# All four up products in the route's part, and filler products moved and added at PE's waits

**Trace summary.** One profiled execution on the slowest core, in us unless ns is written; L12 is line 12 of the kernel. 1 busy time (PEld: TensorE's weight loads), 2 busy tenths in 40 slices (PEclk: granted clock), 3 DMA queues, 4 the chain that ended last, 5 costly groups with the idle time before them and its releaser, 6 DMA issues. The chain is left out here.

```text
span 338.4 us, 4329 instructions; the slowest of 8 cores (325.8 to 338.4 us)
## 1 busy us (share of the span) xinstructions
PE 279.0 (82%) x1431; PEld 189.2 (56%) x1431; DVE 221.7 (66%) x619; ACT 121.0 (36%) x224; POOL 75.2 (22%) x96
## 2 busy tenths in 40 slices
PE   8966988999968697879799999797888998884950
PEld 3534988999844454545456764454555564442450
DVE  3885452589983988989877654595996561056350
ACT  1570153244421325342544223211125547713400
POOL 2450061334700570000000000048541111102020
PEclk9997985579999659999999999899897999998785
DMA  6877799000000000000000000027767000000001
GB/s 188 209 229 152 202 320 326 23 0 1 2 0 1 0 2 1 0 0 0 2 0 1 0 2 1 0 74 167 160 162 187 3 2 4 1 2 0 0 1 39
DMA packets 15693, 20.83 MB, mean 62 GB/s; under 512 B 3600, under 2 KB 9888, under 8 KB 15664
## 3 DMA queue, kind: packets, MB, share of 16 engines
q1 hardware_dynamic: 14880, 19.37, 21.6%
q10 hardware_dynamic: 784, 1.11, 1.5%
HBM read 13.86 MB, written 0.26 MB: 42 GB/s over the span
## 5 line engine op out<-in xcount | busy, mean ns | idle before, releaser
L90 PE MATMUL bank<-ballast 128*128 128x512 bf16 x158 | 40.9, 412 | 1.4 <-POOL ballast L181 1.4
L841 PE MATMUL bank<-XT_high,own_w_high 128*128 128x512 f32 x64 | 36.4, 569 | 3.2 <-PEq L161 3.2
L903 ACT ACTIVATE own_ffn_silu<-bank 128x512 f32<-128x512 f32 x32 | 18.7, 597 | 47.0 <-PE bank L841 47.0
L851 PE MATMUL bank<-own_ffn_product,own_w_raw 128*128 128x512 f32 x64 | 35.0, 635 | 0.2 <-ACT Z L897 0.2
L1366 DVE TENSOR_REDUCE own_la_latent_peak<-bank 128x1 f32<-128x512 f32 (+3 forms) x44 | 26.8, 638 | 11.4 <-PE bank L1213 10.9
L964 DVE TENSOR_TENSOR own_ffn_product<-own_ffn_silu,bank 128x512 f32<-128x512 f32 x32 | 21.7, 681 | 11.4 <-DVE XB L951 5.7
L1325 ACT ACTIVATE own_la_prob<-bank 128x512 f32<-128x512 f32 (+1 forms) x44 | 23.2, 559 | 16.1 <-PE bank L1235 10.5
L90 PEld LDWEIGHTS bank<-ballast 128*128 128x128 bf16 x158 | 16.5, 106 | 21.4 <-issue 7.2
L841 PE MATMUL bank<-XT_high,own_w_low 128*128 128x512 f32 x64 | 26.6, 416 | 0.0
L841 PE MATMUL bank<-XT_low,own_w_high 128*128 128x512 f32 x64 | 26.4, 413 | 0.0
L1129 POOL TENSOR_TENSOR own_la_parts<-own_la_kr,own_la_parts 128x512 fp32r<-128x512 f32 x2 | 2.5, 1274 | 100.6 <-ACT own_la_parts L1338 100.6
(11 more groups left out here) (326 smaller groups left out, 602.2 us busy)
## 6 DMA issues: line engine op xcount, KB each, us to landing
own_w_raw<-in_ffn_w SPq DMA_DIRECT2D x8, 768.0 KB, 14.2
own_la_stack<-own_la_parts SPq DMA_DIRECT2D x20, 128.0 KB, 2.5
own_la_stack<-Z SPq DMA_DIRECT2D x20, 128.0 KB, 2.4
X<-in_x SPq DMA_DIRECT2D x8, 256.0 KB, 7.1
w_wk<-in_wk SPq DMA_DIRECT2D x1, 512.0 KB, 7.7
w_wqT<-in_wqT SPq DMA_DIRECT2D x1, 512.0 KB, 7.5
w_wv<-in_wv SPq DMA_DIRECT2D x1, 512.0 KB, 6.4
w_wo<-in_wo SPq DMA_DIRECT2D x1, 512.0 KB, 6.7
```

The lines of the kernel that those rows point to most:

```text
L90: self.nc.tensor.matmul(bank[:, :], self.ballast[:, 0:P], self.ballast[:, :], start=True, stop=True)
L841: last = nc.tensor.matmul(o[:, :], matrix[of_weight][:, e, c * P:(c + 1) * P], p.XT_parts[of_token][:, :], start=(i == 0), stop=(i == len( ...
L851: nc.tensor.matmul(bank[Y][:, :], down[:, e, c, :], product[n % RING][:, :], start=(c == 0), stop=(c == FC - 1)).then_inc(S["narrowed"], 1)
L903: a(silu[n % 2][:, :], bank[n % PAIRS_UP * 2][:, :], ACT.Silu).then_inc(S["silued"], 1)
```

**Timings so far.**

| what | value |
|---|---|
| median of 3 runs | 338.76 us (338.28 to 339.68) |
| the profiled execution's own time | 339.95 us |
| span of the slowest core (core 7) in it | 338.4 us |
| spans of the eight cores | 325.8 to 338.4 us |
| granted TensorE clock, mean, core 7 / core 1 | 0.898 / 0.952 |
| PE / VectorE / ScalarE busy on core 7 | 82% / 66% / 36% |
| filler products on core 7 | 158, 40.9 us busy |

**Computes.**

```python
x = x + L0_attn(layernorm(x))    # 16 heads of 64; queries of 512 tokens, keys and values of 8 chunk means
x = x + L0_ffn(layernorm(x))     # 8 experts, F = 512, silu(g) * u; Sinkhorn of 20 iterations over
                                 # all 4096 tokens, then the top 2 of 8
x = x + L1_attn(layernorm(x))    # 16 heads of 8, lifted to 32 latents with rotary embedding, causal softmax
x = L1_ffn(layernorm(x))         # 16 experts of width 32, each takes tokens by route
def _L1_ffn_ref(x, wg, bg, w1, b1, w2, b2, gamma, beta):
    scores = softmax(x @ wg + bg); mask = one_hot(top_k(scores, 2)).sum(-2)
    route = scores * mask / (sum over the batches + 1e-6) * capacity
    _, seq_ids = top_k(route_e, S // 2)                 # 256 tokens of each batch for each expert
    h = gelu(einsum("ebld,edf->eblf", xg, w1) + b1)     # the up products
    out = einsum("eblf,efd->ebld", h, w2) + b2          # the down products
    z = x + scatter_add(out)
    return layernorm(z) * gamma + beta
```

**Patch.**

`UP_EARLY` goes from 2 to 4, so that all four up products with their gelu stand in the route's part (in four banks), and the last part has none. Fillers: 10 more after the last batch's transposes in the front part, 3 before `turn_values`, 6 before the first `turn_attention`; the 26 in the experts' second step become 16 before and 10 behind the plan's guarded total; in the latent part 14 become 22 for group 2, 5 are new for group 3, and 8 are new before the first shifted scores, where the wait for the peaks now comes last; in the route's part 3 are new before the output product; in the last part 12 are new before the count of zeros, 4 stay behind it, and 2 are new before the wait for the chosen experts.

```diff
--- before.py
+++ after.py
@@ -49,7 +49,7 @@
 SPLIT = (("high", "high"), ("high", "low"), ("low", "high"))
 VW = 32
 MIX_STEP = 23
-UP_EARLY = 2
+UP_EARLY = FC
 FIRST_STEP, PACE = 0, (1, 1)
 SPLIT_EARLY = B
 
@@ -232,7 +232,7 @@
                 for t in range(TT):
                     last = nc.tensor.transpose(bank[TURN[b % len(TURN)]][:, t * P:(t + 1) * P], x[:, t, :], p.ident[:, :])
                 last.then_inc(S["turned"], 1)
-                p.keep_running(bank[VALUES], 4)
+                p.keep_running(bank[VALUES], 4 if b < LAST else 14)
             pe.wait_ge(consts_loaded, 16 * len(p.consts))
             nc.tensor.matmul(bank[GATES][:, 0:E0], p.share[:, :], p.gateT[:, :], start=True, stop=True).then_inc(S["gate_summed"], 1)
             pe.wait_ge(keys_loaded, 16 * len(p.weights_k))
@@ -277,6 +277,7 @@
 
             def turn_values():
 
+                p.keep_running(bank[VALUES], 3)
                 pe.wait_ge(S["voT"], 1)
                 for b in range(B):
                     of_batch = w["voT"][:, b].rearrange("p j s -> p (j s)")
@@ -288,6 +289,7 @@
 
                 pe.wait_ge(S["divided"], b + 1)
                 if b == 0:
+                    p.keep_running(bank[OWN_TURN], 6)
                     pe.wait_ge(S["vo"], 1)
                 else:
                     pe.wait_ge(S["attnT"], b)
@@ -864,9 +866,10 @@
             for n in range(STEPS):
                 widen(n)
                 if plan and n == 1:
-                    p.keep_running(bank[Y], 26)
+                    p.keep_running(bank[Y], 16)
                 for i in range(plan.GUARDED if plan and n == 1 else 0):
                     plan.pe_total(pe, i)
+                    p.keep_running(bank[Y], 10)
                 for i in hooks.get(n - 1, ()):
                     plan.pe_total(pe, plan.GUARDED + i)
                 if n >= LAG:
@@ -1202,8 +1205,8 @@
                     banks = score_banks(attends)
                     i, o, nk = (g + 2) % NG, bank[banks[j % len(banks)]], (t + 1) * P
                     if j == 0:
-                        if not attends and g == 2:
-                            p.keep_running(bank[Y], 14)
+                        if not attends and g >= 2:
+                            p.keep_running(bank[Y], 22 if g == 2 else 5)
                         wait_stacked(pe, u + 3)
                     wait(pe, "maxed", N * (u + 3) + max(j - len(banks) + 1, 0))
                     for n, h in enumerate(heads):
@@ -1227,10 +1230,12 @@
                     if j == 0 and g == 0:
                         wait(pe, "q_low", NG)
                         wait(pe, "maxed", N * 3)
+                    before = j - 3 if j >= 3 else last_in(j, SHIFT) - N
+                    wait(pe, "exped", N * u + before + 1 + N)
+                    if j == 0 and g == 0:
+                        p.keep_running(o, 8)
                     if j == 0:
                         wait(pe, "peak_placed", 32 * (u + 1))
-                    before = j - 3 if j >= 3 else last_in(j, SHIFT) - N
-                    wait(pe, "exped", N * u + before + 1 + N)
                     for n, h in enumerate(heads):
                         last = nc.tensor.matmul(o[:, n * nq:(n + 1) * nq], ks[g][:, h, k * P:(k + 1) * P], qs[g][:, h, k * P:T],
                                                 start=(n == 0), stop=(k < CUT and n == len(heads) - 1))
@@ -1435,7 +1440,7 @@
     best, total = sb("best", [P, TT]), sb("sum", [P, TT])
     S = {k: p.sem(f"{name}_{k}") for k in ("y_turned", "yc", "projected", "normed", "x4_turned", "x4T", "routed",
                                            "shifted", "exped", "framed", "framed_link", "var", "guess", "dve", "act", "upped")}
-    UP, ADD, TURN, HALF = (4, 5), (1, 7), (2, 6), TT // 2
+    UP, ADD, TURN, HALF = (4, 5, 0, 1), (1, 7), (2, 6), TT // 2
 
     with nc.Block() as block:
         @block.gpsimd
@@ -1449,6 +1454,7 @@
             for t in range(TT):
                 last = nc.tensor.transpose(bank[0][:, t * P:(t + 1) * P], p.Y[:, t, :], p.ident[:, :])
             last.then_inc(S["y_turned"], 1)
+            p.keep_running(bank[UP[0]], 3)
             pe.wait_ge(S["yc"], 1)
             for t in range(TT):
                 last = nc.tensor.matmul(bank[ADD[t // HALF]][:, t % HALF * P:(t % HALF + 1) * P], yc[:, t * P:(t + 1) * P], w["cprojT"][:, :],
@@ -1546,10 +1552,10 @@
     flat = [P, TT, E1]
     zero, taken, skipped = sb("zero", flat, BF16), sb("taken", flat, BF16), sb("skipped", flat)
     few, crowd = sb("few", [P, E1]), sb("crowd", [P, 1])
-    TAKEN_BANK, SPREAD, SUM, COUNT, UP = 0, (1, 2, 3, 4), (5, 0, 6, 7), 5, (6, 7)
+    TAKEN_BANK, SPREAD, SUM, COUNT = 0, (1, 2, 3, 4), (5, 0, 6, 7), 5
     BELOW, ALL = slice(0, TT * E1), slice(TT * E1, TT * E1 + E1)
     BY_DVE = TT // 2
-    S = {k: p.sem(f"{name}_{k}") for k in ("upped", "gelued", "zeroed", "counted", "taken", "few", "turned", "copied", "spread", "masked", "summed", "dve", "act",
+    S = {k: p.sem(f"{name}_{k}") for k in ("zeroed", "counted", "taken", "few", "turned", "copied", "spread", "masked", "summed", "dve", "act",
                                            "var", "guess", "centred", "weighted", "based", "ready", "stored", "pool")}
     ov = out.rearrange("(t p) d -> p t d", p=P)
     line = lambda x: x[:].rearrange("p t e -> p (t e)")
@@ -1571,10 +1577,6 @@
         def _(pe):
             tile = lambda t: slice(t * P, (t + 1) * P)
 
-            def up():
-                for c in range(UP_EARLY, FC):
-                    nc.tensor.matmul(bank[UP[c % 2]][:, :], w["up"][:, c * P:(c + 1) * P], p.x4T[:, :], start=True, stop=True).then_inc(S["upped"], 1)
-
             def count_zeros():
 
                 pe.wait_ge(S["zeroed"], 1)
@@ -1596,14 +1598,13 @@
                     nc.tensor.matmul(bank[SPREAD[c]][:, :], p.expert_of[:, c, :], p.chosen_b[:, :], start=True, stop=True).then_inc(S["spread"], 1)
 
             if by_sign:
+                p.keep_running(bank[SPREAD[0]], 12)
                 count_zeros()
-            up()
-            if by_sign:
                 p.keep_running(bank[SPREAD[0]], 4)
                 turn_taken()
+                p.keep_running(bank[SPREAD[0]], 2)
                 pe.wait_ge(S["copied"], 1)
             spread_chosen()
-            pe.wait_ge(S["gelued"], FC - UP_EARLY)
             if by_sign:
                 pe.wait_ge(S["copied"], 2)
                 pe.wait_ge(S["few"], 1)
@@ -1619,11 +1620,6 @@
         @block.scalar
         def _(act):
             a = nc.scalar.activation
-            if not by_sign:
-                act.preload_act_table_set("gelu_and_others")
-            for c in range(UP_EARLY, FC):
-                act.wait_ge(S["upped"], c - UP_EARLY + 1)
-                a(p.wide[:, c, :], bank[UP[c % 2]][:, :], ACT.Gelu, bias=w["b1"][:, c:c + 1]).then_inc(S["gelued"], 1)
             if by_sign:
                 act.wait_ge(S["turned"], 1)
                 a(p.chosen_b[:, :], bank[TAKEN_BANK][0:E1, :], ACT.Copy).then_inc(S["copied"], 1)
@@ -1644,8 +1640,6 @@
                 c.link(v.tensor_reduce(crowd[:, :], few[:, :], AX, ALU.max))
                 v.tensor_copy(p.crowded[:, :], crowd[0:1, :])
             for k in range(FC):
-                if k >= UP_EARLY:
-                    dve.wait_ge(S["gelued"], k - UP_EARLY + 1)
                 dve.wait_ge(S["spread"], k + 1)
                 v.tensor_tensor(hidden[:, k, :], p.wide[:, k, :], bank[SPREAD[k]][:, :], ALU.mult).then_inc(S["masked"], 1)
             for t in range(TT):

```

**Effect.** The kernel now needs 3.5% less time.

The changed kernel takes 327.18 us in the median of 4 runs (325.11 to 331.28) against 338.52 us (338.24 to 339.68): a ratio of 0.9645, 95% interval 0.9553 to 0.9737. That is 11.3 us less, and inside the range that was forecast.

What follows compares the result with a forecast made beforehand. It took PE to bound 50 to 68 us wherever TensorE's clock is low: 338.8 less 6 (front) less 4 (tail) plus about 0.7 (latent part, plan) is 329.5 us; range 323 to 335.5 us, faster by over 0.5% with 0.88.

Steps and rivals of the forecast that it cites:

- The front part: From 50 to 68 us PE bounds wherever its clock is low; ten fillers fit the 2.90 us wait ahead; about 6 us.
- The 6 us forecast for the slowest core: Front part, if the clock holds: half of the 18 us less what others would bound, about 6 us won back.
- The parts add up: Whole kernel: 338.8 less 6 less 4 plus about 0.7 is 329.5 us.
- The tail: Last part: four ups fit into waits, count maybe a microsecond later, net about 2 us; down products about 2 more.
- a microsecond was allowed: Last part: twelve fillers before the count, 3.1 us, may delay it by a microsecond.
- where 2 were forecast: Last part: the down products, 5.37 us at a low clock, gain about 2 us with fuller waits ahead.
- The fillers in the plan move little on their own: Fillers in the plan and in the latent part move little on their own; the sum adds about 0.7 us.
- The latent part: Up to 1 us lost where eight fillers stand before the first shifted scores, against a dip avoided.
- Size of a filler: A filler costs about 0.26 us in the mean, so ten fit into the first wait, 2.90 us.

**Why the prediction was right, and where a step of it was wrong.**

**The main cause.** The gain of 11.3 us (338.5 to 327.2) is that PE no longer holds up the chain of work as long at three places. Between the two profiled executions the start of the last sum moved by 11.5 us on the slowest core and 6.7 us in the mean of the eight: 2.5 us of the mean in the front part, where the clock dips less; 1.1 us at the plan's first total, which no longer waits for fillers; 4.7 us in the tail, where the up products and a low clock stood in the way; 0.4 us in two stages between them; with 1.5 us given back ahead of the latent part's first shifted scores and 0.5 us in the experts. The parts were then taken out of the changed kernel one at a time. In the time (of other chips, where the kernel before took 338.4 to 340.6 us) and in the mean of all eight cores' times (the mean core, 321.7 us), this cost: the front fillers 4.6 and 2.1 us, the shorter row of fillers before the plan's total 4.9 and 2.8 us, the moved up products 5.9 and 5.0 us, the latent part's fillers 1.3 and 0.6 us.

**The front part: right that the clock sets the stretch, not shown which wait sets the clock.** The prediction said that PE bounds the stretch from 50 to 68 us wherever its clock is low, that idle time of PE ahead causes it, and that the ten fillers fit into a wait of 2.90 us. They did fit: the wait shrank to 0.74 us, the summaries started at the same time, and the granted clock of 24 to 33 us was 1.00 on all 48 cores of the six traced kernels that had these fillers, against 0.69 to 0.89 on 30 of 32 cores of those that had not, with PE busy 8.2 to 8.3 against 6.0 to 6.1 of 9 us. The clocks go by two levels, 1.2 and 2.4 GHz, and a mean between them is a stretch with both. By the Trainium skill's page "TensorE: Matmul & The Clock Gate", section "What's actually happening", a clock gate sets the level by how busy PE has been of late. The trace agrees in this window on 78 of 80 cores, but two cores had 1.00 with PE busy 6.1 us, and a core without the front fillers stayed at 0.50 from 50 to 68 us with PE busy for all 18.00 us, which the rule alone does not explain; there the measurement stands.

This first dip cannot have been what slowed the later stretch: from 37 to 44.5 us the clock was back at 1.00 on all 80 traced cores. The later dip starts at 45.8 to 50.3 us, near the shorter waits of 1.2 and 1.4 us. It came on 12 of 32 cores without the front fillers and on 13 of 48 with them, but lasted 7 to 24 us in the former and 3 to 10 us in the latter. The ten, three and six fillers were never run apart, so which of them shortened it stays open. The later dip is not all of the gain either: on the cores that never had it the column sums were ready at 98.8 us in the mean without the fillers and at 96.9 with them.

The 6 us forecast for the slowest core compare with 6.8 us (latest start of the plan's total at 108.4 us before, 101.6 after; 0.3 us of it at the plan's fillers). That the two agree is in part luck: the forecast reckoned with the low clock gone from that core, and the slowest core after the change still had a dip there, of 6.9 us. The prediction also spoke of the clock as the one thing that separates the cores. The traces show a second one: ScalarE waits for the experts' weights to land before it makes an operand (`w_voT`) that PE needs. With the front fillers in, the 13 cores with the later dip are just those on which PE waited 0.65 us or more for that operand; on the other 35 it waited 0.32 us or less. Twice the wait was over 5 us:

```profile
50.05 0.47 PE L284 MATMUL bank<-ident,w_voT 128*128 128x128 f32 x1 [5.65 <-ACT w_voT L380]
```

(That is core 7 of the changed kernel with 26 fillers before the plan's total, the latest core of its trace.)

**The parts add up: not borne out.** The prediction added 6 us for the front to 4 us for the tail. The front fillers alone, on the kernel before, took nothing off: 338.9 us. The column sums came 1.9 us earlier in its trace, but the total waited 1.9 us for the 26 fillers, the two stretches of the latent part took 2.4 us longer, with the clock low at the first shifted scores on six of eight cores (two of eight before), and the latest core had waited 5.55 us for the operand just named. In the changed kernel, with the other parts in, the same fillers were worth 4.6 us of the time and 2.1 us of the mean core.

**The tail: right in its mechanism, 4 us forecast and 4.7 measured.** The two up products that took 3.76 us between the count and the turned mask moved into idle time of PE, and VectorE's wait for the spread masks fell from 5.24 to 1.35 us. The twelve fillers delayed the count by 0.8 us, where a microsecond was allowed. The down products went from 5.37 to 3.84 us, so 1.5 us where 2 were forecast; the products between mask and hidden layer gained the rest of what the clock gave. What the prediction did not say is how far the two depend on each other: with the products moved and no filler added, the stretch fell by 0.7 us only (14.8 to 14.1), as PE then stood idle 3.4 us before the count and the down products took 5.89 us.

**The fillers in the plan move little on their own: wrong, the step that failed.** Before, 26 fillers stood ahead of the product that totals the plan's column sums. They took 5.6 to 6.2 us, and the product started 1.4 us in the mean after the sums were ready; ScalarE and VectorE, which carry the Sinkhorn chain there, waited for it. With 16 it starts 0.2 us after its sums. Put back, the 26 made it 2.3 us late, and cost 2.8 us of the mean core; the 4.9 us of the time also hold another chip and, in the traced run, a wait of 5.65 us in the front part. The profile before had shown it: a row of fillers that runs straight into the product behind it, with no idle time between, while the product's input is ready earlier (at 103.38 us on core 0, the product at 105.56), means that the fillers and not the input ended the wait.

**The latent part: a cost between the profiles, a gain in the runs.** Up to 1 us was allowed for the eight fillers before the shifted scores, against a dip avoided, and the sum counts 0.7 us lost. The eight cost 1.3 us in the trace: PE had already waited 1.84 us for the last of its inputs, so their 1.89 us lay on the path but for what the clock gave. Without them the next stretch was as fast (41.1 us). With the whole latent part as it was before, that stretch took 43.2 us in the mean, and the kernel lost 1.3 us of the time and 0.6 us of the mean core. That points to a gain of the latent fillers together, though 0.6 us is no more than the uncertainty of such a mean. By difference it is the 8 and 5 fillers added for groups 2 and 3, ahead of waits for transfers, that hold the clock; they were not put back alone.

**Size of a filler.** The prediction used 0.26 us in the mean. Ahead of the plan's total 16 took 3.63 us at the full clock, 0.23 us each, and six took 2.59 us at the low one on a core of the changed kernel, 0.43 us each. The same page of the Trainium skill, section "Wait — 56ns, not 53.3ns?", gives 0.216 and 0.427 us from start to start for 512 columns; the trace agrees, with 0.22 and 0.43 us from start to start on core 0 of the changed kernel.

**What stays open.** Whether 1.3 us can be won by taking the eight fillers out is not shown by the times (328.0 against 327.2 us, spread over 4 us). Nor is it shown why the dip in the latent part is more frequent with the front fillers where the latent fillers are not in (13 of 16 cores, against 9 of 24 without the front fillers), nor what the wait for `w_voT` costs on the slowest core.

**What to carry to other kernels.**

A filler belongs ahead of a wait, never in place of it: lay it into idle time that the trace shows, count it at the low clock too, and look whether the product behind it then starts with no idle time. If it does, and its input was ready earlier, the filler is on the path. When work is moved out of a stretch that PE bounds, fill what it leaves, as the low clock took most of the gain back here; and where the time is that of the slowest of several cores, compare stages over all cores of each trace, not the slowest core with the slowest. Before a late core is put down to its clock, look for a wait on a transfer on it.

**What the runs showed of the hardware.**

The same program on eight cores, each with its own data and nothing exchanged, spread over 12.6 us in one profiled execution (325.8 to 338.4 us), and the four slow cores (331.5 us and more; the others 327.3 and less) were those with the clock at 0.68 or less from 50 to 68 us, or low in the latent part. A stretch that is bound by PE can stay at the low clock with PE busy throughout: core 1 of the changed kernel without front fillers was busy 18.00 of 18 us from 50 to 68 us at 0.50. A dip need not end because PE has work; and the same products ran at 1.00 on core 1 of the kernel before.

The clock can fall and come back several times in a part: on core 7 of the kernel before it was 0.86 from 24 to 33 us, 1.00 from 37 to 44.5 and 0.50 from 50 to 68. A transfer that lands late on one core can outweigh a clock dip: in the kernel before with the front fillers ScalarE stood idle 8.07 us for one on core 3, and PE 5.55 us behind it. The column sums came at 105.6 us there, and at 100.1 and 101.8 us on the two other cores with a dip.
